# The second grouped attention loop: a fifth pair of query tiles takes three fp32r products, and the last key/value block is projected one step later

## The diff under test

The tuple `kv_steps` of A5 ends in 13 and not in 12, so block 5 of the next group's keys and values is projected in step 13; and `halves` holds pair 4 as well. `last_whole`, which is `A5.halves`, takes pair 4 too.

```diff
         A5 = attention(NKV, True, OwnSems(sem, "a5", True), a["wq2"], a["wkv2"], a["wo2"],
-                       12, 12, 4, (12, 1, 4, 8), (7, 9, 10, 10, 11, 12), XCh, XCl, cols5, wk5,
-                       (0, 1, 2, 3), 6 * NKV - 4, 4)
+                       12, 12, 4, (12, 1, 4, 8), (7, 9, 10, 10, 11, 13), XCh, XCl, cols5, wk5,
+                       (0, 1, 2, 3, 4), 6 * NKV - 4, 4)
```

## The computation

```python
kv = jnp.concatenate([context, latents], axis=1)
q = rms_norm((latents @ Wq).reshape(bsz, q_len, 32, 128).transpose(0, 2, 1, 3), q_norm_w)
k = rms_norm((kv @ Wk).reshape(bsz, kv_len, 8, 128).transpose(0, 2, 1, 3), k_norm_w)
v = (kv @ Wv).reshape(bsz, kv_len, 8, 128).transpose(0, 2, 1, 3)
qg = q.reshape(bsz, 8, 4, q_len, 128)
scores = jnp.einsum('bhgqd,bhkd->bhgqk', qg, k) * scale
probs = jax.nn.softmax(scores, axis=-1)
out = jnp.einsum('bhgqk,bhkd->bhgqd', probs, v)
return out.transpose(...).reshape(bsz, q_len, 4096) @ Wo
```

## Baseline

| what | before |
|---|---|
| time, median of 3 runs (lowest to highest) | 1471.64 us (1468.66 to 1477.26) |
| profiled execution: its own time / its span | 1468.78 us / 1466.9 us |
| PE, DVE, ACT, POOL busy, whole span | 94%, 73%, 47%, 58% |
| PE busy in the stretch 1086 to 1160 us | 73.61 of 74.00 us |
| DVE, ACT, POOL busy in the same stretch | 52.17, 34.97, 45.26 us |
| granted TensorE clock in that stretch | 1.00 of full speed |

### One profiled run, no edit

One profiled execution on the slowest core, in us unless ns is written; L12 is line 12 of the kernel. 1 busy time (PEld: TensorE's weight loads), 2 busy tenths in 40 slices (PEclk: granted clock), 3 DMA queues, 4 the chain that ended last, 5 costly groups with the idle time before them and its releaser, 6 DMA issues.

```text
span 1466.9 us, 26885 instructions
## 1 busy us (share of the span) xinstructions
PE 1384.3 (94%) x8098; PEld 1202.9 (82%) x8098; DVE 1067.5 (73%) x1920; ACT 695.3 (47%) x1391; POOL 852.3 (58%) x871
## 2 busy tenths in 40 slices
PE   6787798899999999999999999999999999999987
PEld 5555697688888888888888889889898989898875
DVE  7687775588888878788875776776767676767654
ACT  4884563454545545445424454444445453544321
POOL 4922363576766767577545574747475664747350
PEclk9999899999999999999999999999999999999998
DMA  4100352587877778677852665665747474656560
GB/s 164 51 1 16 122 182 78 172 283 224 272 234 251 250 237 271 221 248 247 296 174 72 206 220 155 199 195 159 234 136 257 138 242 135 218 161 200 184 226 29
DMA packets 200465, 269.88 MB, mean 184 GB/s; under 512 B 12595, under 2 KB 144051, under 8 KB 199891
## 3 DMA queue, kind: packets, MB, share of 16 engines
q1 hardware_dynamic: 200402, 269.12, 57.3%
HBM read 167.36 MB, written 101.71 MB: 183 GB/s over the span
## 4 chain that ended last, share of the span: by engine, by line
PE 72%; DVE 9%; issue 7%; ACT 5%; POOL 3%; DMA 2%; SPq 0%; POOLq 0%; ACTq 0%; DVEq 0%
PE bank L775 18%; PE bank L776 18%; PE bank L777 18%; PE bank L920 9%; PE bank L2058 3%; DMA moved<-PR 2%; ACT P L1737 2%; PE bank L885 1%; PE bank L2088 1%; DVE negm L1156 1%; POOL WQh L1258 1%; DVE negm L1148 1%; POOL PR L1325 1%; PE bank L1967 1%; ACT PR L1044 1%
## 5 line engine op out<-in xcount | busy, mean ns | idle before, releaser
L1325 POOL TENSOR_SCALAR PR<-PR,lrec 128x768 f32<-128x768 f32 x256 | 239.0, 934 | 314.8 <-DVE lrec L1161 314.6
L1169 DVE STREAM_TRANSPOSE PT<-PD 128x768 f32<-128x768 f32 x256 | 248.0, 969 | 26.6 <-DMA PD<-moved 24.6
L1040 ACT ACTIVATE PR<-bank,nmx,qsc 128x768 f32<-128x768 f32 x128 | 127.0, 992 | 242.7 <-DVE nmx L1153 222.4
L1044 ACT ACTIVATE PR<-bank,negm 128x768 f32<-128x768 f32 x128 | 115.4, 902 | 197.7 <-DVE negm L1156 192.6
L920 PE MATMUL bank<-PT,V 128*128 128x256 f32 x780 | 183.7, 386 | 9.1 <-issue 7.3
L775 PE MATMUL bank<-KTh,qTh 128*128 128x512 f32 (+1 forms) x512 | 182.3, 356 | 9.1 <-ACT PR L1040 4.2
L776 PE MATMUL bank<-KTl,qTh 128*128 128x512 f32 (+1 forms) x512 | 173.9, 340 | 0.0
L777 PE MATMUL bank<-KTh,qTl 128*128 128x512 f32 (+1 forms) x512 | 173.2, 338 | 0.0
L920 PEld LDWEIGHTS bank<-PT,V 128*128 128x128 f32 x780 | 146.8, 194 | 28.8 <-issue 10.2
L1156 DVE TENSOR_REDUCE negm<-bank 128x1 f32<-128x768 f32 x128 | 120.9, 945 | 25.1 <-PE bank L777 23.0
L1148 DVE TENSOR_REDUCE negm<-bank 128x1 f32<-128x768 f32 x128 | 120.7, 943 | 12.9 <-PE bank L777 12.7
(11 more groups left out here) (272 smaller groups left out, 3664.9 us busy)
## 6 DMA issues: line engine op xcount, KB each, us to landing
moved<-PR SPq DMA_DIRECT2D x256, 384.0 KB, 3.0
PD<-moved SPq DMA_DIRECT2D x256, 384.0 KB, 3.6
WQraw<-in_wq SPq DMA_DIRECT2D x64, 256.0 KB, 3.8
WOraw<-in_wo SPq DMA_DIRECT2D x64, 256.0 KB, 4.3
WKVraw<-in_wkv SPq DMA_DIRECT2D x16, 512.0 KB, 5.2
GUraw<-in_gu SPq DMA_DIRECT2D x8, 896.0 KB, 5.2
WDraw<-in_wd SPq DMA_DIRECT2D x7, 512.0 KB, 3.3
C2raw<-in_ctx SPq DMA_DIRECT2D x1, 2048.0 KB, 11.2
```

The costliest lines, as they stand in the source:

```text
L1040: act.activation(dst, src, ACT.Exp, bias=nmx[:, t % 4:t % 4 + 1], scale=qsc[:, h % 2, qt:qt + 1], accum_out=lsum[:, t % 4:t % 4 + 1]).then ...
L1044: act.activation(dst, src, ACT.Exp, bias=negm[:, t % 4:t % 4 + 1], accum_out=lsum[:, t % 4:t % 4 + 1]).then_inc(s.exp_done, 1)
L1169: v.transpose(dst.rearrange("p k (c j) -> p c k j", c=4), PD[:, t % 4, :].rearrange("p (c k i) -> p c k i", c=4, i=32))\
L1325: pool.tensor_scalar(PR[:, t % 4, :], PR[:, t % 4, :], lrec[:, t % 4:t % 4 + 1], 1.0, ALU.mult, ALU.mult).then_inc(s.pn, 1)
```

## On the chip

The edit cost 1.2% of the run time.

| what | before | after |
|---|---|---|
| time, median | 1472.35 us | 1489.43 us (1486.74 to 1490.84) |
| ratio, with 95% interval | | 1.0121 [1.0104, 1.0137] |
| span of the profiled execution | 1466.9 us | 1484.9 us |
| PE busy over the span | 1384.3 us | 1387.0 us |
| mean granted clock over the span | 0.982 | 0.976 |

The kernel is 1.2% slower, some 17 us. From the two pages, costliest groups of instructions: count, busy time and mean of one, then the engine's idle time before them and what ended it. The first line is of the kernel before, the others of the changed one.

The account below looks back on a forecast made before the run. PE was taken to bound the second loop; seven groups at 1.1 us give 7.7 us, the prologue up to 1 us, counted as less; the sum, about +7 us, gave 1478.5 us, range 1468 to 1484 us.

Parts of the forecast that it names:

- PE bounds the loop, so new PE idle is lost time: Second loop: PE is busy 73.61 of 74.00 us at full clock, so PE work removed less new waits counts.
- Three products save 0.5 us per pair, 3.5 us in all: Pair 4, first and six middle groups: three fp32r products take 2.16 us against 2.67 us in plain fp32.
- Low part late on DVE, PE waits: Step 14: DVE releases pair 4 about 4.45 us after the scores start, not 2.85 us; 1.6 us of new PE idle.
- The net is 1.1 us per group: Second loop: 1.6 us of new idle less 0.5 us saved per group; seven groups give 7.7 us.
- PE catches nothing up later, and the delayed maximum of tile 15 keeps the scores of step 1 late: After pair 4: PE, being full, regains none of the delay; step 1's scores stay about as late.
- The prologue adds up to 1 us: Prologue: exchanged order of query square sums and block 5 may add up to 1 us, counted as less.

## Afterwards

### Why the prediction was right or wrong

A group of the second loop has 16 steps, one for each tile of 128 query rows. A pair of tiles is "split" when ScalarE writes its high part and DVE its low part, so that PE can multiply it as three fp32r products. Groups 1 to 6 are the middle ones, each 80.9 us before the change.

The main cause of the 17 us: with pair 4 split, PE needs the pair's low part from DVE, and DVE, which works in order, comes to it in step 14 only behind the squares of key/value block 5 and the maximum of tile 14. PE stands idle for 2.19 us in each of groups 1 to 6, and in four of them it does part of the products behind this wait at half clock. Apart, by one kernel each: with the move of block 5 alone the kernel took 1479.81 us (ratio 1.0056), with the split alone 1476.73 us (1.0043), and with both but PE kept busy by useless matmuls during the wait 1483.93 us (1.0087). With both as they were made it is 1.0121; the last 0.34%, about 5 us, is the clock. The spans of the two profiled executions differ by 18.0 us: in groups 1 to 6 9.4 us for the wait, less what the three products save, and 4.8 us for the clock; 1.1 us in group 0, 1.6 us in the prologue, and 1.0 us where both kernels do the same.

- "PE bounds the loop, so new PE idle is lost time." Right: PE's busy time hardly changed (1384.3 to 1387.0 us) while the span grew by 18.0 us.
- "Three products save 0.5 us per pair, 3.5 us in all." The size held where the clock did: 2.26 us for pair 4 in the run with the split alone, start to next start, against 2.67 us in plain fp32, so 0.4 us.
- "Low part late on DVE, PE waits." The mechanism was right, its size too small. It was put at 1.6 us, by a low part that ends 4.45 us after the step's scores start, in place of a product that started 2.85 us after them. Measured was 5.10 us to the start of pair 4, and a wait of 2.19 us. Of the missing 0.65 us, 0.13 us lie between the end of the low part and PE's first product, and the rest is mostly the square of block 5: 0.93 us, where the sum had the 0.29 us of another step. GpSimd's 1.29 us subtraction of a weight's high part, begun at 1108.47, runs beside it until 1109.76, and the square ends at 1109.91. Over the traces of all six kernels the 398 squares made while GpSimd was idle took 0.28 to 0.30 us; the 63 that overlap this subtraction took 0.50 to 1.30 us, where no other square took over 0.42 us, and each of them ended 0.15 us after the subtraction did. So the square is held until the subtraction ends; no run took the subtraction away. The Trainium skill, "GPSIMD Engine Reference", section "Key points", says that GpSimd shares its SBUF interfaces with VectorE, and that there is contention with VectorE's instructions that have two SBUF inputs; the square has its tile as both inputs, and by that rule, the trace agrees.
- "The net is 1.1 us per group." This is the step that failed, and it failed twice. First, the prediction counted the wait as idle time only and every matmul behind it at full clock: nothing stood in the sum for the clock, which cost 4.8 us in groups 1 to 6. In group 3 the granted clock behind the wait was 0.51, and pair 4 took 3.65 us where the sum had 2.16 us. Second, with the clock held at full by the useless matmuls the net is still 1.57 us in the middle groups and not 1.1 us, since the wait was mis-sized. As changed it is 1.6 to 3.7 us.
- "PE catches nothing up later, and the delayed maximum of tile 15 keeps the scores of step 1 late." Not so: before the change PE waited 0.24 us for an exponential ahead of the scores of step 1, and in groups 2 to 6 of the changed kernel this wait is gone. Pair 4 starts 2.25 us later than before, its products save 0.42 us, and these 0.24 us come back, which gives the 1.6 us of the groups at full clock.
- The prediction had the delay by block 5 only in the way of the low part. A second chain was just as tight: maximum 14, exponential 14, the low half of the next group's keys, first scores of that group. It had 0.1 us of slack, so that the move of block 5 costs 0.87 us per group even when pair 4 is left whole. In the changed kernel PE doesn't wait for these keys, as it comes to them later still; the same delay stands there in the wait for the low part, 2.19 us with the move and 1.33 us without.
- "The prologue adds up to 1 us." Measured 1.6 us, nearly all of it two waits: PE waits 1.18 us for the squares of the queries, which block 5 had covered, and 0.45 us in place of 0.10 us ahead of the first key transposes.

The range, 1468 to 1484 us, ended below the time mainly because of the clock. With the clock held, 1483.93 us, the kernel lay at the upper end of the range, and there too because the wait was longer than the sum had it.

### What to carry to other kernels

Before work is shifted to an engine that isn't the bottleneck, read for the step in question, not for the span, when its result is needed and what stands before it in that engine's order: 73% busy says nothing of it. Look at how near each wait of the bottleneck engine was before the change (here 0.1 us), as a chain with no slack costs as soon as anything upstream moves. And count a wait of TensorE of some 2 us as perhaps more than its length: here 2.19 us of it were followed by up to 1.4 us lost to half clock, in some groups and not in others, and cheap matmuls in the gap won that back.

### What the runs showed of the hardware

- A PE idle time of 1.30 to 1.33 us was followed by full clock in each of the seven groups of the kernel with the split alone (pair 4's matmuls lie 0.12 us apart); one of 2.19 us by full clock in some groups and by 0.51 in others, in one and the same execution; one of 3.7 to 3.8 us, with block 5 projected in step 14, by 3.4 us or more of half clock in all seven. The half clock behind the 2.19 us costs on average (14.2 - 9.4) / 6 = 0.8 us per middle group.
- Useless matmuls of 1.9 us per group in that gap make the kernel faster, not slower: 1483.93 us with them (ratio 1.0087), 1489.43 us without (1.0121).
- A square of 128x128 on DVE takes 0.29 us when GpSimd is idle. Begun during a two-input subtraction of 128x512 on GpSimd it ends 0.15 us after the subtraction does, whenever it began: 0.50 to 1.30 us in 63 cases, 0.93 us in step 14 of the changed kernel.
